# Two transformer blocks on eight cores: the order of dense steps, of copies from PSUM and of the first loads is set anew

## The chip, the cores and the metric

One Trainium2 chip. The batch of 32 sequences is split over 8 cores, four sequences each; the cores work alone, each with its own copy of the weights. The metric is the device time of the slowest core in microseconds (us). Before: 461.09 us, the median of three runs, the lowest 459.89.

## The reference

All in float32. Two blocks follow one another on x of 32 x 100 x 256 with a condition vector (256) and a context of 361 x 192 for each sequence. Cut to what matters:

```python
# block 0 (16 heads of 16)
mod = silu(c) @ W_ada + b_ada                  # shifts and scales for three norms
x = x + attend(qkv of modulate(ln(x)))  @ W_proj + b_proj
ctx = text @ W_ctx + b_ctx
x = x + attend(h2 @ W_q, ctx @ W_k, ctx @ W_v) @ W_out + b_out
x = x + gelu_tanh(h3 @ W_fc1 + b_fc1) @ W_fc2 + b_fc2
# block 1 (16 heads of 64)
x = attn(adaln(x), adaln(x)) + x               # rotary queries and keys
x = attn(adaln(x), ln(context)) + x            # rotary, 361 keys
x = gelu(adaln(x) @ ff_w1 + ff_b1) @ ff_w2 + ff_b2 + x
```

## The kernel before

Each core runs one hand-ordered program for its four sequences (0 to 3), written engine by engine with semaphores. Attention is cut into 160 groups. A group of self attention holds four heads (100 x 400 scores), one of cross attention one head (100 x 361). `Schedule.ORDER` gives the order of the attentions: block 0 self for the four sequences (groups 0 to 15), block 0 cross for sequences 0 to 2 (16 to 63), block 1 self for 0 and 1 (64 to 71), block 0 cross for 3 (72 to 87), block 1 cross 0 (88), block 1 self 2 and 3 (104 to 111), block 1 cross 1, 2 and 3 (112 to 159). Every engine walks the groups in pairs. In iteration n TensorE makes the scores of groups n and n+1 (L1431), transposes the probabilities of n-2 and n-1 (L1445), then the dense steps of slots n and n+1, then the value products of n-4 and n-3 (L1494). VectorE takes the maxima (L1032), ScalarE the exponentials (L986). Scores have two PSUM banks, so a pair of scores waits for the exponentials of the pair before it (`prob_ready`). The transposed probabilities are copied out of PSUM by ScalarE (L996) for the groups in the list `ACT_COPIES`, by VectorE (L1040) for the others.

Everything else is a dense step with a name `kind/block/sequence/index`; `a` stands for sequences 0 and 1 and `b` for 2 and 3. The kinds: `mod0a`, `mod0b`, `mod1` products for the modulation (4 columns each), `foldb` (1 column), `foldk`, `foldv` (256 columns) context weights multiplied together, `hot` a product of a constant tile that nobody reads (L1265), `st` variance, `nm` normalised x (L1140), `t` its transpose (TensorE L1306, eviction by ScalarE L893), `q`, `k`, `v`, `q2`, `ck`, `cv` projections, `qs`, `ks`, `ws` splits of float32 into two parts, `r1`/`r2`, `n1`/`n2` softmax sums spread out and applied, `b1` a bias, `o1`/`o2` output projections (added to x by VectorE, L1171), `bias` x plus a bias row (GpSimd, L796), `f1`, `f2` the MLP, `cst`, `cnm`, `ct` the layernorm of the context and its transpose. In block 1 each `q`, `k`, `q2` and `ck` is evicted by ScalarE (L834), multiplied and shuffled by VectorE (L1105, L1107) and finished by two operations of GpSimd (L774, L775).

The table `TIMETABLE` puts each dense step into a slot, and within a slot in an order. All engines that take part in a step read it: TensorE and ScalarE do a step in its slot; VectorE and GpSimd do their part of a step that ScalarE takes part in one slot later, unless it has a "!". Dense steps rotate over three PSUM banks in TensorE's order, so a step waits for the eviction of the one three before (`free_bank`); `hot` takes a bank too. SP issues the first loads in the order of the list `LOADS` before its first wait, ScalarE's queue loads the condition and x. Only after them SP waits for events of the program and loads block 1's weights.

Of the kernel before, what the change touches and what calls it, by code (L numbers as in the profile page):

```python
# [109 lines left out]
def together(L, s, mlp=False):  # L110
# [28 lines left out]
  10: n1/0/1/0 nm/0/0/1 b1/0/1/0 r1/0/2/0 cv/0/0/0
  11: bias/0/0/1  # L140
  12: o1/0/1/0 st/0/1/1 mod0b v/0/3/0 nm/0/1/1 t/0/a/1
  13: ck/0/0/1! n1/0/2/0 q2/0/a/0!
  14: cv/0/0/1 cv/0/1/0 qs/0/0/0
  17: b1/0/2/0
  19: r1/0/3/0 n1/0/3/0
  20: qs/0/0/1
  21: cv/0/1/1 o1/0/2/0
  22: st/0/2/1 b1/0/3/0
  24: o1/0/3/0 st/0/3/1
  26: qs/0/1/0 ws/1/0/0 bias/0/3/1  # L150
  27: bias/0/1/1
  28: nm/0/3/1 ws/1/0/1 nm/0/2/1
  29: ck/0/1/1
  30: r2/0/0/0 t/0/b/1
  33: q2/0/b/0
  34: n2/0/0/0! b2/0/0/0 qs/0/1/1 bias/0/2/1
  37: o2/0/0/0 st/0/0/2
  38: ws/1/0/2
  39: ws/1/0/3 bias/0/0/2
  40: cv/0/2/0 nm/0/0/2 qs/0/2/0  # L160
  43: ck/0/2/0
  44: ck/0/2/1! ws/1/0/4! ws/1/0/5!
  45: cv/0/2/1 qs/0/2/1 r2/0/1/0
  48: ck/0/3/0!
  50: n2/0/1/0 ws/1/0/6
  51: b2/0/1/0
# [2 lines left out]
  54: cv/0/3/0 nm/0/1/2
  55: t/0/a/2  # L170
  56: f1/0/a/0 bias/0/1/2 f1/0/a/1 f1/0/a/2 f1/0/a/3 f2/0/0/0
  57: f2/0/0/1 ws/1/0/7 f2/0/1/0 st/1/0/0 f2/0/1/1 nm/1/0/0 st/1/1/0
  58: nm/1/1/0
  59: hot/0/1/0 cv/0/3/1 t/1/a/0
  60: k/1/a/0
  61: k/1/a/1! k/1/a/2 q/1/a/0 q/1/a/1!
  62: v/1/1/0 q/1/a/2! k/1/a/3
  63: q/1/a/3
  64: qs/0/3/0
# [1413 lines left out]
```

How the kernel before makes its waits and increments, by code:

```python
        def wait_query_slot(engine, L, s, r):  # L515
            before = query_group(L, s, r) - QUERY_SLOTS
            if before >= 0:
                of_block0 = SEQS * (H // QUERY_HEADS[0])
                L_ = int(before >= of_block0)
                s_, r_ = divmod(before - L_ * of_block0, H // QUERY_HEADS[L_])
                engine.wait_ge(sc_ready, plan.first[L_, "cross", s_] + QUERY_HEADS[L_] * (r_ + 1))
# [100 lines left out]
        def features_done(engine, kind, L, s, p):  # L623
            if L == 0:
                engine.wait_ge(act_done, ACTS["b" + kind[1], L, s, p])
            else:
                engine.wait_ge(dve_done, DVES["n" + kind[1], L, s, p])
# [28 lines left out]
                def load_context0(s):  # L657
                    if s >= 2:
                        sp.wait_ge(dense_ready, max(LIN["cv", 0, s - 2, 1], LIN["ck", 0, s - 2, CW[0] - 1]))
                    load(ctxT[:, s % 2], a["ctxT"][s], f"ctx0_{s}")
# [1 line left out]
                def load_context1(s):  # L663
                    sp.wait_ge(dense_ready, LIN["ct", 1, s - 1, CC - 1] if s else context0_read)
                    whole, rest = MCH[-1]
                    for at_, width in ((0, DC), (DC, REST)):
                        tokens = a["ctx"][s, :, DC - width:DC]
                        load(ctx_in[:, 0:NM - 1, at_:at_ + width], tokens[0:whole].rearrange("(t p) d -> p t d", p=MP), "ctx1")
                        load(ctx_in[0:rest, NM - 1, at_:at_ + width], tokens[whole:M], "ctx1")
```

## Time and profile before

| | |
|---|---|
| runs | 459.89, 461.09, 515.68 us |
| profiled execution | 462.56 us |
| its span, slowest core (3) | 460.5 us |
| spans of the eight cores | 454.7 to 460.5 us |
| TensorE busy | 431.0 us, 94% |
| ScalarE, VectorE, GpSimd busy | 286.7, 283.8, 196.3 us |
| chain that ended last | TensorE 71%, VectorE 10%, ScalarE 8%, GpSimd 4% |
| DMA | 22.65 MB, most of it in the first 34 us |

The busy times say which engine has work nearly all the time; the waits of that engine say when it had not; the granted clock says how fast it was. 460.5 us is core 3's, and the rows below are of that core unless they say otherwise.

### The profile page before, as it was taken

To read this page: it belongs to the slowest core of one execution; us is meant where nothing else is said; L and a number is where in the kernel's file an instruction comes from. 1 tells how busy PE (TensorE), PEld (TensorE's weight loads), DVE (VectorE), ACT (ScalarE), POOL (GpSimd) and SP (SyncE) were. 2 spreads that over 40 slices of the span, in tenths; PEclk is the share of its full clock that TensorE was granted. 3 is DMA by queue.
4 is the path that set the end of the run, shared out by engine and by line. 5 is a ranking of instruction groups with operands and counts; after the bars stand their busy time and mean duration, and the time that the engine had idled before them with its cause. 6 is when DMAs were issued, how large, how long until landed. Compare 5 with 4: busy or idle time off the path is not lost.

```text
span 460.5 us, 10317 instructions; the slowest of 8 cores (454.7 to 460.5 us)
## 1 busy us (share of the span) xinstructions
PE 431.0 (94%) x3544; PEld 344.3 (75%) x3544; DVE 283.8 (62%) x733; ACT 286.7 (62%) x938; POOL 196.3 (43%) x234
## 2 busy tenths in 40 slices
PE   3998899999999896998998999999989999999997
PEld 3886687677678774777786878688778887887786
DVE  2344625667652573586887367578789885858731
ACT  1167855577675644845677465686594679678632
POOL 3102013063520288241866529756528845554210
PEclk9989968899999999999999999999999999999999
DMA  7970000952200000301000050000010000000000
GB/s 196 318 248 11 2 2 22 338 191 59 72 22 0 2 1 0 125 3 34 1 2 1 1 191 27 8 2 2 1 33 1 3 1 1 1 1 1 19 2 19
DMA packets 11062, 22.65 MB, mean 49 GB/s; under 512 B 4016, under 2 KB 7328, under 8 KB 9604
## 3 DMA queue, kind: packets, MB, share of 16 engines
q1 hardware_dynamic: 10448, 21.58, 15.2%
q8 instruction: 30, 0.49, 0.4%
q10 hardware_dynamic: 564, 0.41, 0.3%
q14 instruction: 20, 0.16, 0.1%
HBM read 21.58 MB, written 0.41 MB: 48 GB/s over the span
## 4 chain that ended last, share of the span: by engine, by line
PE 71%; DVE 10%; ACT 8%; issue 4%; POOL 4%; DMA 2%; ACTq 0%; POOLq 0%; DVEq 0%
PE dense L1235 42%; PE score L1431 10%; PE turned L1445 9%; PE features_out L1494 8%; ACT arena L986 5%; DVE arena L1032 2%; POOL arena L775 2%; POOL arena L774 2%; DMA arena<-in_x 2%; DVE arena L1105 1%; PE dense L1306 1%; PE dense L1363 1%; DVE arena L1058 1%; DVE arena L1140 1%; DVE arena L1171 1%
## 5 line engine op out<-in xcount | busy, mean ns | idle before, releaser
L1235 PE MATMUL dense<-arena 128*128 128x200 f32 (+9 forms) x928 | 199.7, 366 | 11.5 <-DMA arena<-in_wada 7.9
L1235 PEld LDWEIGHTS dense<-arena 128*128 128x128 f32 (+4 forms) x928 | 152.8, 191 | 37.6 <-issue 14.6
L986 ACT ACTIVATE arena<-score,arena 100x361 f32<-100x361 f32 (+1 forms) x256 | 113.2, 463 | 46.6 <-DVE arena L1032 46.0
L1032 DVE TENSOR_REDUCE arena<-score 100x1 f32<-100x361 f32 (+1 forms) x160 | 78.9, 534 | 44.7 <-PE score L1431 44.1
L774 POOL TENSOR_TENSOR arena<-arena 128x361 f32<-128x361 f32 (+1 forms) x56 | 60.7, 1084 | 65.1 <-DVE arena L1107 62.6
L1445 PE MATMUL turned<-arena 100*128 100x100 f32 (+2 forms) x512 | 63.4, 262 | 0.0
L1445 PEld LDWEIGHTS turned<-arena 100*128 100x128 f32 (+2 forms) x512 | 49.3, 147 | 18.0 <-issue 16.5
L775 POOL TENSOR_TENSOR arena<-arena 128x361 f32<-128x361 f32 (+1 forms) x56 | 59.8, 1069 | 4.4
L986 ACT ACTIVATION_READ_ACCUMULATOR arena<-score,arena 100x1 f32 x256 | 54.7, 213 | 0.0
L996 ACT COPY arena<-turned 128x300 f32<-128x300 f32 (+1 forms) x77 | 33.0, 428 | 33.4 <-PE turned L1445 33.3
L1494 PE MATMUL features_out<-arena 128*64 128x100 f32 (+5 forms) x1024 | 51.9, 255 | 0.0
L1431 PE MATMUL score<-kc,q_split 64*100 64x362 f32 x384 | 47.7, 353 | 3.4 <-ACT arena L986 2.8
L762 POOL TENSOR_TENSOR arena<-arena 100x1 f32<-100x1 f32 (+1 forms) x28 | 17.6, 629 | 77.3 <-DVE arena L1063 76.6
L1494 PEld LDWEIGHTS features_out<-arena 128*64 128x64 f32 (+5 forms) x1024 | 41.8, 124 | 11.2 <-issue 7.4
L1105 DVE TENSOR_TENSOR arena<-arena 128x361 f32<-128x361 f32 (+1 forms) x56 | 36.4, 649 | 14.6 <-ACT arena L834 13.7
L790 POOL COPY arena<-arena 100x512 f32<-100x512 f32 (+1 forms) x24 | 13.9, 580 | 71.6 <-DVE arena L1053 41.1
L834 ACT ACTIVATE arena<-dense 128x361 f32<-128x361 f32 (+1 forms) x56 | 27.3, 495 | 21.6 <-DVE kc L1184 11.9
L1431 PEld LDWEIGHTS score<-kc,q_split 64*100 64x100 f32 x384 | 26.8, 162 | 18.1 <-ACT arena L986 9.1
L1171 DVE TENSOR_TENSOR arena<-dense,arena 100x256 f32<-100x256 f32 x40 | 16.8, 421 | 35.5 <-PE dense L1235 35.3
L1040 DVE COPY arena<-turned 128x300 f32<-128x300 f32 (+1 forms) x83 | 37.5, 476 | 0.4 <-PE turned L1445 0.2
L1235 PE MATMUL dense<-ctx_split,ck_split 128*128 128x362 f32 x160 | 33.4, 345 | 0.9 <-DVE ctx_split L1155 0.4
L1235 PE MATMUL dense<-cv_split,ctx_split 128*128 128x512 f32 (+1 forms) x120 | 33.1, 409 | 0.0
(73 smaller groups left out, 434.6 us busy)
## 6 DMA issues: line engine op xcount, KB each, us to landing
arena<-in_w_f SPq DMA_DIRECT2D x4, 1024.0 KB, 11.0
arena<-in_ctxT SPq DMA_DIRECT2D x4, 270.8 KB, 9.6
arena<-in_wmod SPq DMA_DIRECT2D x1, 1024.0 KB, 10.8
arena<-in_wada SPq DMA_DIRECT2D x1, 1024.0 KB, 9.8
arena<-in_w_q SPq DMA_DIRECT2D x1, 1024.0 KB, 9.3
arena<-in_w_k SPq DMA_DIRECT2D x1, 1024.0 KB, 11.6
arena<-in_w_v SPq DMA_DIRECT2D x1, 1024.0 KB, 14.6
arena<-in_w_o SPq DMA_DIRECT2D x1, 1024.0 KB, 15.9
```

The costliest lines, as they stand in the source:

```text
L774: then_wait(nc.gpsimd.tensor_tensor(runs, runs, repeat(cos[:, 0:n], shape), ALU.mult))
L775: nc.gpsimd.tensor_tensor(dst, dst, swapped[:, ri % ROPE_SLOTS, 0:reps * n], ALU.add).then_inc(pool_done, 1)
L834: return nc.scalar.activation(dst, dense_bank(step)[:, 0:reps * n], ACT.Copy, scale=SCALE[1] if kind in ("q", "q2") else 1.0)
L986: ins = nc.scalar.activation(prob[:, n % PROBS, k * keys:(k + 1) * keys], score[0:N, n % SCORE_BANKS, k * keys:(k + 1) * keys], ACT.Exp, b ...
L996: nc.scalar.copy(probT[0:p, n % TURNED_PROBS, 0:width], turned[0:p, n % TRANSPOSE_BANKS, 0:width])\
L1032: nc.vector.tensor_reduce(negmax[:, n % PROBS, 0:heads], score[0:N, n % SCORE_BANKS, 0:heads * keys].rearrange("p (h k) -> p h k", h=heads ...
L1040: nc.vector.tensor_copy(probT[0:p, n % TURNED_PROBS, 0:width], turned[0:p, n % TRANSPOSE_BANKS, 0:width])\
L1105: then_wait(nc.vector.tensor_tensor(sw.rearrange("p (r n) -> p r n", n=n), dst.rearrange("p (r n) -> p r n", n=n), repeat(sin[:, 0:n], [P, ...
L1235: mm = nc.tensor.matmul(out_, stationary, moving, start=(n == 0), stop=(n == len(pairs) - 1))
L1431: mm = nc.tensor.matmul(acc, query, key, start=start, stop=stop)
L1445: mm = nc.tensor.transpose(turned[0:mn, n % TRANSPOSE_BANKS, t * N:(t + 1) * N], prob[:, n % PROBS, m0:m0 + mn], ident[0:N, 0:N])
L1494: mm = nc.tensor.matmul(acc, vals, probs, start=start, stop=stop)
```

## The change

Three lists of the class `Schedule` are replaced: the order of SP's first 20 loads, the table of dense steps, and the list of groups whose transposed probabilities ScalarE copies (77 before, 79 now). No instruction's shape changes. Of the four `hot` products three stay: one at the start (slot -1) is gone, one moves from slot 59 to 76, one from 77 to 63, one stays in 77. 89 other dense steps of TensorE are in another slot, most by one to three; many more are in another place within their slot. The slots of `ws`, `st`, `nm`, `bias`, `qs` and `ks` on the other engines move with them. The table is one line longer, so every line below it has a number higher by one in the changed kernel.

```diff
 LOADS = """
-    wada cols factor_ctx ident factor_v factor_k w0_co w0_qk wmod sin w0_v ctx0_0 w0_cq w0_o wada_rest w0_f1
-    w0_f2 rows cos ctx0_1
+    factor_ctx cols ident wada factor_v factor_k w0_qk rows w0_o w0_cq w0_v ctx0_1 cos wmod wada_rest sin
+    ctx0_0 w0_f2 w0_f1 w0_co
 """
...
 TIMETABLE = """
-  -1: silu st/0/1/0 st/0/0/0 nm/0/1/0 mod0a nm/0/0/0 hot/0/2/0 t/0/a/0 foldb st/0/3/0 st/0/2/0 nm/0/3/0 foldv
-      q/0/a/0 k/0/a/0 r1/0/0/0 v/0/0/0 nm/0/2/0
+  -1: st/0/1/0 silu st/0/0/0 nm/0/1/0 nm/0/0/0 st/0/3/0 mod0a t/0/a/0 st/0/2/0 nm/0/2/0 foldb r1/0/0/0 nm/0/3/0
+      bias/0/3/0 bias/0/0/0 q/0/a/0 k/0/a/0 v/0/0/0 bias/0/1/0 t/0/b/0
...
 ACT_COPIES = """
-    0 3 5 7 9 10 16 17 23 25 28 30 36 39 46 48 51 52 53 54 56 57 58 59 60 61 62 63 68 69 70 72 82 83 84 85 86 87
+    3 7 8 9 10 19 22 23 25 27 31 36 37 38 39 45 47 51 53 54 56 57 60 61 65 67 69 71 72 73 74 75 79 81 82 84 85 86
```

TensorE from its first product to the second pair of scores, before:

```order
L1235 MATMUL dense<-arena 128x4 x8
L1265 MATMUL dense<-arena 128x256
L1306 MATMUL dense<-arena 128x100 x4
L1235 MATMUL dense<-arena 128x1 x8
L1235 MATMUL dense<-arena 96x256 x4
L1235 MATMUL dense<-arena 128x200 x8
L1235 MATMUL dense<-arena 100x256 x2
L1431 MATMUL score<-arena 100x100 x8
L1306 MATMUL dense<-arena 128x100 x4
L1235 MATMUL dense<-arena 96x256 x4
L1235 MATMUL dense<-arena 128x4 x16
L1431 MATMUL score<-arena 100x100 x8
```

The same stretch of TensorE in the changed kernel (L1235 has become L1236, and so on):

```order
L1236 MATMUL dense<-arena 128x4 x8
L1307 MATMUL dense<-arena 128x100 x4
L1236 MATMUL dense<-arena 128x1 x8
L1236 MATMUL dense<-arena 128x200 x8
L1236 MATMUL dense<-arena 100x256 x2
L1307 MATMUL dense<-arena 128x100 x4
L1432 MATMUL score<-arena 100x100 x8
L1236 MATMUL dense<-arena 96x256 x4
L1236 MATMUL dense<-arena 128x4 x16
L1432 MATMUL score<-arena 100x100 x8
L1446 MATMUL turned<-arena 100x100 x8
L1236 MATMUL dense<-arena 128x200 x8
```

The products of the constant tile (L1265) are gone. foldv, the first row of 96x256, is no longer ahead of q and k (128x200); the second transposes stand ahead of the first scores instead of behind them; q of sequences 2 and 3 is next to its k.

TensorE behind the first MLP of block 0, from the last transposed group to the next scores; 105x256 is cv/0/3/1, L1306 is t/1/a/0. Before:

```order
L1445 MATMUL turned<-arena 105x100
L1265 MATMUL dense<-arena 128x256
L1235 MATMUL dense<-arena 105x256 x2
L1306 MATMUL dense<-arena 128x100 x4
L1494 MATMUL features_out<-arena 32x100 x12
L1431 MATMUL score<-kc_0_50,q_split 100x362 x6
```

In the changed kernel:

```order
L1446 MATMUL turned<-arena 105x100
L1307 MATMUL dense<-arena 128x100 x4
L1236 MATMUL dense<-arena 105x256 x2
L1495 MATMUL features_out<-arena 32x100 x12
L1432 MATMUL score<-kc_0_50,q_split 100x362 x6
```

The constant product has left, and the transposes of block 1's first input now stand ahead of cv/0/3/1. On ScalarE ws/1/0/7 goes from ahead of both steps to behind them, and with it GpSimd's part.

TensorE at the second MLP of block 0, from f1 (128x200) to t/1/b/0 (L1306); 128x512 and 105x512 are cv/1/0/4 and cv/1/0/5, L1341 is ct/1/1/0. Before:

```order
L1235 MATMUL dense<-arena 128x200 x16
L1235 MATMUL dense<-arena 100x256 x16
L1235 MATMUL dense<-cv_split,ctx_split 128x512 x5
L1235 MATMUL dense<-cv_split,ctx_split 105x512 x5
L1341 MATMUL dense<-arena 128x128 x2
L1341 MATMUL dense<-arena 128x105
L1306 MATMUL dense<-arena 128x100 x4
```

In the changed kernel:

```order
L1236 MATMUL dense<-arena 128x200 x16
L1236 MATMUL dense<-arena 100x256 x16
L1236 MATMUL dense<-cv_split,ctx_split 105x512 x5
L1307 MATMUL dense<-arena 128x100 x4
L1432 MATMUL score<-kc_49,q_split 100x362 x6
```

cv/1/0/4 has gone ahead of the MLP and ct/1/1/0 behind it, so one product step is left between f2 and the transposes. Ahead of the MLP, o2/0/3/0 now stands ahead of its neighbour cv. In block 1's first MLP f1/1/a/2 and ct/1/3/1 change places, and f2/1/0/0 comes directly behind the next scores.

## Rows read from the trace of the kernel before

**Rows 1.** Page, part 1, and the cores' spans with mean granted clock.

```profile
PE 431.0 (94%) x3544; PEld 344.3 (75%) x3544; DVE 283.8 (62%) x733; ACT 286.7 (62%) x938; POOL 196.3 (43%) x234
...
core 3: 460.5 us, clock 0.981
...
core 5: 454.7 us, clock 0.992
```

**Rows 2.** TensorE's waits: for whom, us in total, times, longest.

```profile
PE dense L1235 <- DMA arena<-in_wada: 7.9, 1, 7.9
PE score L1431 <- ACT arena L986: 5.0, 10, 1.0
PE dense L1306 <- DVE arena L1140: 4.6, 5, 1.4
PE score L1431 <- POOL arena L775: 3.9, 2, 2.0
PE dense L1235 <- ACT arena L893: 1.3, 2, 0.7
...
PE dense L1235 <- ACT arena L972: 0.9, 1, 0.9
```

**Rows 3.** Busy us by stretch: PE, PEld, DVE, ACT, POOL, then granted clock, DMA.

```profile
7.80:20.50 12.70, 12.22 (x47) 10.47 (x48) 4.84 (x24) 1.41 (x4) 2.35 (x4) 1.00 1.02 305
...
30.70:34.10 3.40, 3.40 (x27) 3.21 (x27) 2.69 (x13) 0.71 (x3) 0.00 (x0) 0.50 0.48 139
...
61.40:71.70 10.30, 10.30 (x48) 7.77 (x47) 1.54 (x7) 3.12 (x9) 0.00 (x0) 0.50 0.01 2
```

**Rows 4.** Groups by form from 16.8, from 25.4, from 73.0: busy us, mean ns.

```profile
L1235 PE MATMUL dense<-arena 128*96 128x256 f32 x8 | 3.7, 645 | 0.0
...
L1235 PE MATMUL dense<-arena 128*96 128x256 f32 x8 | 1.9, 379 | 0.0
...
L1235 PE MATMUL dense<-arena 96*105 96x256 f32 x4 | 1.0, 380 | 0.0
```

**Rows 5.** Timeline of the start (start us, us), and DMA issues (KB, us to landing).

```profile
7.87 3.55 PE L1235 MATMUL dense<-arena 128*128 128x4 f32 x16 [7.87 <-DMA arena<-in_wada]
11.28 1.20 PE L1265 MATMUL dense<-arena 128*128 128x256 f32 x2
12.88 0.90 PE L1306 MATMUL dense<-arena 100*128 100x100 f32 x4 [0.40 <-DVE arena L1140]
...
2.56 1.33 SPq L655 DMA_DIRECT2D arena<-in_ident  x1
...
arena<-in_ident SPq DMA_DIRECT2D x1, 64.0 KB, 7.6
```

**Rows 6.** Timeline of TensorE, rows with idle time ahead, 36 to 80 us.

```profile
36.55 0.95 PE L1431 MATMUL score<-arena 64*100 64x100 f32 x16 [1.03 <-ACT arena L986]
...
48.63 2.30 PE L1235 MATMUL dense<-arena 128*100 128x256 f32 x8 [0.96 <-ACT arena L856]
...
79.05 0.74 PE L1431 MATMUL score<-kc,q_split 64*100 64x362 f32 x6 [0.54 <-ACT arena L986]
```

**Rows 7.** Timeline around t/1/a/0, and another normalisation of VectorE.

```profile
152.69 1.38 DVE L1140 TENSOR_SCALAR arena<-arena 100x256 f32<-100x256 f32 x1
...
152.66 1.26 POOL L801 TENSOR_TENSOR cv_split<-arena,cv_split 64x512 fp32r<-64x512 f32 x1
...
154.22 0.54 PE L1306 MATMUL dense<-arena 100*128 100x100 f32 x4 [1.19 <-DVE arena L1140]
...
267.62 0.41 DVE L1140 TENSOR_SCALAR arena<-arena 100x256 f32<-100x256 f32 x1
```

**Rows 8.** Timeline of TensorE around the second MLP of block 0.

```profile
249.85 0.54 PE L1306 MATMUL dense<-arena 100*128 100x100 f32 x4 [1.31 <-DVE arena L1140]
...
268.18 0.53 PE L1306 MATMUL dense<-arena 100*128 100x100 f32 x4 [0.27 <-DVE arena L1140]
270.76 1.42 PE L1235 MATMUL dense<-arena 128*128 128x200 f32 x7 [0.71 <-ACT arena L893]
```

More of the change, by code:

```diff
@@ L139 @@
[L139 to L166, printed above, removed]
+   2: q/0/b/0 k/0/b/0
+   4: foldv
+   5: n1/0/0/0
+   7: v/0/1/0 ck/0/1/0 b1/0/0/0
+   8: o1/0/0/0 st/0/0/1 r1/0/1/0 ck/0/0/0!
+  10: r1/0/2/0 v/0/2/0 cv/0/0/0 bias/0/0/1 n1/0/1/0
+  11: nm/0/0/1 b1/0/1/0
+  12: o1/0/1/0 st/0/1/1 qs/0/0/0 nm/0/1/1 r1/0/3/0 mod0b t/0/a/1 v/0/3/0
@@ new lines @@
+  13: ck/0/0/1! q2/0/a/0!
+  14: n1/0/2/0
+  15: cv/0/1/0 b1/0/2/0
+  16: qs/0/0/1 cv/0/0/1
+  19: n1/0/3/0!
+  20: o1/0/2/0 b1/0/3/0
+  23: st/0/2/1
+  24: o1/0/3/0 st/0/3/1 cv/0/1/1
+  25: qs/0/1/0 ws/1/0/0 bias/0/3/1
+  27: nm/0/2/1
+  28: bias/0/1/1 nm/0/3/1
+  29: ck/0/1/1 ws/1/0/1!
+  30: t/0/b/1
+  31: r2/0/0/0
+  33: q2/0/b/0 qs/0/1/1
+  34: n2/0/0/0!
+  35: b2/0/0/0
+  36: bias/0/2/1
+  37: o2/0/0/0
+  38: ws/1/0/2 st/0/0/2
+  39: bias/0/0/2 nm/0/0/2 ck/0/2/0! ws/1/0/3!
+  41: cv/0/2/0
@@ L167 @@
+  44: cv/0/2/1 qs/0/2/0
+  45: ws/1/0/4 ws/1/0/5 ck/0/3/0
+  48: qs/0/2/1
+  49: ck/0/2/1
+  50: n2/0/1/0
+  51: r2/0/1/0 ws/1/0/6 b2/0/1/0
   52: o2/0/1/0
   53: st/0/1/2
[L169 to L179, printed above, removed]
@@ new lines @@
+  61: k/1/a/2 q/1/a/0 q/1/a/1!
+  62: q/1/a/2!
+  63: hot/0/4/0 q/1/a/3 v/1/0/0 k/1/a/3!
+  64: v/1/1/0
+  65: v/1/0/1
+  66: qs/0/3/0 ck/0/3/1 r2/0/2/0
+  67: n2/0/2/0!
+  68: r1/1/0/0 n1/1/0/0! b2/0/2/0
+  69: bias/1/0/0 v/1/1/1 r1/1/0/1
+  70: o1/1/0/0 r1/1/1/0 cst/1/0/0
+  71: r1/1/1/1 bias/1/1/0 n1/1/0/1!
+  72: o2/0/2/0 st/0/2/2 n1/1/1/0
+  73: o1/1/0/1
+  74: cnm/1/0/0
+  75: st/1/0/1 qs/0/3/1 n1/1/1/1! o1/1/1/0 nm/1/0/1
+  76: bias/1/0/1 o1/1/1/1 st/1/1/1 hot/0/1/0
+  77: nm/1/1/1 ct/1/0/0! hot/0/0/0 t/1/a/1 ct/1/0/1
@@ new lines @@
+ 137: f1/1/a/0 f1/1/a/1 ks/1/2/6! f1/1/a/2 ct/1/3/1
+ 138: ks/1/2/7 f2/1/0/0
+ 139: ck/1/3/0! ck/1/3/1
+ 140: qs/1/3/0 cv/1/3/0
+ 141: bias/1/3/1 n2/1/2/0! ks/1/3/0 ck/1/3/2 bias/1/2/1
+ 142: ks/1/3/1 r2/1/2/1
+ 143: cv/1/3/1 f1/1/a/3 ck/1/3/3 ks/1/3/2
+ 144: f2/1/1/0 ck/1/3/4
+ 145: o2/1/2/0 qs/1/3/1! ks/1/3/3
+ 146: n2/1/2/1
+ 147: cv/1/3/2 ks/1/3/4
+ 148: ck/1/3/5 qs/1/3/2!
+ 149: qs/1/3/3! ck/1/3/6!
+ 150: o2/1/2/1 st/1/2/2 ks/1/3/5! r2/1/3/0
+ 151: bias/1/2/2 f2/1/1/1
+ 152: ck/1/3/7 nm/1/2/2 cv/1/3/3 cv/1/3/4
```

175 lines of the change are left out of this document (73 added, 102 removed), and 4 rows, old and new, of the table ACT_COPIES.

## The prediction

> **What bounds the kernel now.** I read the page's first part, then the spans and clocks of the cores, then TensorE's waits, then the start and each long wait in the timeline, and last the order of the instructions against them. The page: TensorE is busy 431.0 of 460.5 us, the next engine 286.7 [rows 1]. Every product of before is also in the changed kernel, less one on the constant tile, so the change can move only four things: when TensorE begins, how long it stands idle after that, how long it runs at the half clock, and the few us after its last product. The tail order is the same in both. TensorE's waits list the idle part: 7.9 us ahead of the first product, then ten waits for exponentials (5.0 us), five for normalised sequences (4.6), two for the rotations of block 1's first queries and keys (3.9), two for the evictions of step t (1.3), one for a gelu bank (0.9), and six smaller ones of 1.0 us or less that I leave out [rows 2]. The cores' spans show the clock part: core 3 took 460.5 us at a mean clock of 0.981, core 5 454.7 us at 0.992 [rows 1]. In core 3 the granted clock is half in 30.7 to 34.1 and in 61.4 to 71.7 us [rows 3]. It must have been half in the first 12 us of work too: the column says 1.00 there, but eight products of 128x256 took 3.7 us ahead of 20.5, and the same eight 1.9 us at 25.4 [rows 4]. So I take 7.87 to 20.5 us as half clock.
>
> The sum is made against the profiled execution, 462.56 us, which is 1.5 us above the median of the runs, 461.09. A measurement of this kernel can hardly tell 2% (9.2 us) from no change.
>
> **The start.** Four things have to land before the first transposes: wada, cols, wctxT and ident. Before, wada was issued first and its products began at 7.87; the last of the four, ident, was issued at 2.56 and took 7.6, so it was there at 10.2 [rows 5]. Now wada is fourth and ident third, with the same bytes in all four. I take 10.2 for wada: mod0a's 3.55 us of products end at about 13.8. They had been followed by a constant product (1.20 us) and 0.40 us of waiting, so that the transposes began at 12.88 [rows 5]; both go, and the transposes begin at 13.8: **+0.9 us** (bounds: 0, if wada is served as early as before; +2.5, if it lands 1.6 us after ident did). The x sequences come through ScalarE's queue as before. The other loads that move (rows, w0_o, w0_cq and ctx0_1 forward; ctx0_0, w0_f1, w0_f2 and w0_co back) all stand on SP's queue ahead of its first wait, and I cost them at nothing. Their cover is that block 0's first output product stands at 48.6 us [rows 6], long after the first burst of loads. If w0_v or ctx0_1 came late instead, the products v or ck of block 0 would stand idle.
>
> **Half clock at the start.** Before, the rise came at the end of foldv, 3.7 us of products with many columns that followed foldb's one-column products. Now foldb is followed by q, k and v; foldv comes four steps later. The rise may come at the same moment, or a stretch of 3.4 us later, the shortest that rows show [rows 3], which costs half of that, 1.7. foldv, which ran at half, now runs at full speed, but q and k take its place. I take **+0.6** (bounds -0.5 and +1.7).
>
> A rule speaks against this edit. In rows, the engine was busy for 10.30 of 10.30 us in 61.4 to 71.7, and still had half the clock; what it had done just before was mod0b, 32 products of four columns. In 30.7 to 34.1 it had just done mod1, which is of the same kind [rows 3]. The Trainium skill, TensorE: Matmul & The Clock Gate, section "What's actually happening", says that the default state is throttled and that activity releases the throttle. By that rule the rise follows the first product, which now comes 2.4 us later, and one product of warm-up is gone. The term would be +1.2 in place of +0.6 and the sum below -2.1 in place of -2.7. The trace speaks for what kind of products run, not for a busy engine alone, so I keep 0.6.
>
> **Waits for exponentials.** In block 0's self attention a pair of groups needs scores, maxima, exponentials and again scores; where the dense work between two pairs is short, TensorE waits. The order now moves dense steps into those gaps. q/0/b (eight products of 128x200) goes from the pair after to the pair ahead of the score at 36.55, whose wait was 1.03 [rows 6]: gone. cv/0/0/1, 1.0 us of products [rows 4], goes between the scores before 79.05, whose wait was 0.54 [rows 6]: gone. The other eight waits, 3.4 us together [rows 2, 6], are of this kind; cv/0/1/1 and ck/0/2/0 are moved to where three of them were, v/0/1/0 and v/0/2/0 even out two more, and two scores lose cover. I take 0.9 of the 3.4. Together **-2.5** (bounds -4 and -1). The wait of the first output product for ScalarE (0.96) [rows 6] gets its step n1 two slots earlier and loses a bias step behind it: half of it, **-0.5** (0 to -1).
>
> **Block 1's first sequences.** Step t/1/a/0 waited 1.19 us at 154.22 for VectorE's normalisation, which took 1.38 us where another one took 0.41; GpSimd's subtraction of ws/1/0/7 ran beside it for 1.26 [rows 7]. ws/1/0/7 is now behind t and cv on ScalarE, so that GpSimd's part comes after: 1.0 us shorter. The normalisation of the other sequence no longer stands ahead of the last f2's addition: another 0.4. So t can begin 1.4 us earlier. But it has lost its cover: cv/0/3/1 (1.0) now stands behind it and the constant product (0.3 at full clock) has gone. The idle time stays near 1 us and what follows begins about 0.4 earlier. The rotations behind it are one chain on GpSimd, and the two scores that wait for it (3.9 us) [rows 2] move with its start: **-0.4** for all (bounds -1.4 and +1.5).
>
> **Block 0's second MLP.** o2/0/3/0 now stands ahead of a cv, and its sequence's variance ahead of two maxima on VectorE. The wait of t/0/b/2, 1.31 [rows 8], should go. Behind the MLP, t/1/b/0 waited 0.27 with two cv and one ct as cover, and the q behind it 0.71, because ScalarE evicted ct ahead of t [rows 8]. Now the cover is one cv and ct comes later: the first wait grows by 1.0, the second goes. Together **-1.0** (-1.9 to +0.7).
>
> **Later.** q2/1/b/0 accounts for the other 0.6 of the 1.3 of evictions of t [rows 2]; ck/1/1/7 is now put ahead of ct, so 0.4 of it goes. f1/1/a/2 waited 0.9 for a gelu [rows 2] because ct/1/3/1 stood ahead and the bank three steps back was another gelu's; now it is ck's bank, evicted before: -0.9. Together **-1.3** (-1.5 to 0).
>
> Copies from PSUM that change between ScalarE and VectorE number 79 in place of 77 on ScalarE; both engines are idle for over a third of the span [rows 1], and I cost that at nothing. What is late next is unknown, since every step moved uncovers another. The waits that rows 2 lists behind the start come to 15.7 us in 20, 0.8 each; I add two new ones, **+1.5**.
>
> Sum: 0.9 + 0.6 - 2.5 - 0.5 - 0.4 - 1.0 - 1.3 + 1.5 = **-2.7 us**. 462.6 becomes 459.9, and the median of the runs 461.1 becomes **458.4**.
>
> **The rivals.**
> 1. Slower: the head is bound by the clock and ScalarE, not by TensorE's order. The place is 10 to 58 us. The rise comes 6.8 us later than at 20.5 (two of the 3.4 us stretches): +3.4 in place of +0.6, or 2.8 more. The eviction of t/0/b/0 now stands on ScalarE ahead of the first exponentials, about 1.0 more, and the evened pairs gain nothing (1.4 given back with the output's 0.5). -2.7 + 5.2 = +2.5: 463.6. It decides once the head's losses pass 2.7. For it: the half clock of 61.4 to 71.7 shows that a stretch can last three times 3.4 us [rows 3]. Against it: at 36.55 TensorE waited over 1 us, a loss that q/0/b fills.
> 2. Slower: the rotation stage is stretched. Copies cp58, cp59, cp62 and cp63 are now VectorE's, beside GpSimd's chain of 16 operations; one collision cost 1.0 at 152.69 [rows 7]. Four of these put both scores 4 us later: +1.3 net, 462.4, and with the bounds of the second MLP 464.
> 3. Clock luck of the slowest core: if the slowest core has the clock of core 5, 5.8 us less than core 3 [rows 1]: 452.6.
> 4. Nothing moves: the waits only change places: 461.
>
> **How the numbers follow.** Chances: forecast 0.50, rival 1 0.21, rival 2 0.10, rival 3 0.11, rival 4 0.08. The forecast's own bounds are about 454.5 to 462.5; adding the first two rivals gives 465.5 at the top, and most of the third 453.5 at the bottom. Faster by over 2% (below 451.9) needs nearly every bound at its good end, or rival 3 with more: 0.08. Slower by over 2% (above 470.3) needs both slower rivals and a new half-clock stretch or a late load: 0.09. Within 2%: 0.83.
>
> **What would show it.** First product of TensorE near 10.2 us and first transposes near 13.8; eight q products of about 3 us in all, then a rise of speed; no wait at the third pair of scores of block 0; ten exponential waits down from 5.0 to about 2.5; a wait of about 1 us at t/1/a/0 with a 0.41 us normalisation ahead; the second of the two rotation waits ending near 181; no wait at t/0/b/2, but 1.3 us at t/1/b/0; none at f1/1/a/2. The forecast is wrong if TensorE's idle time after the start is not below 18 us, or if the sum of half-clock stretches differs from before by over 5 us.

## The result, and the profile after

The changed kernel took 459.3 us (median of 8 runs, 456.8 to 474.8) against 460.5 us for the kernel before, timed beside it (8 runs, 459.0 to 515.7). The ratio is 0.9964, 95% interval 0.9946 to 0.9982: 1.7 us less by the ratio (0.8 to 2.5), which at 2% is no change, and a small gain by the interval. The forecast was 2.7 us less, with a range of 453.5 to 465.5 us.

In some runs here one die or both ran at a mean clock of 0.93 or less, for either kernel; such cores are left out of all that follows, and where a kernel had too few other runs, only spans of cores are given.

Each run lists the span of each core, so I also use the **mean span** of the cores (with its standard error): before 456.7 us (220 cores, 0.1) at a mean clock of 0.9879, the changed kernel 453.9 us (62 cores, 0.3) at 0.9831. That is 2.8 us less for the mean core. The slowest core gains less. One reason is that the cores lie further apart: their standard deviation is 2.0 us, and was 1.4, and the slowest of eight stands 2.7 us above its mean core, where it stood 2.1 above. That is 0.6 of the 1.1 us between 2.8 and 1.7; the other 0.5 lies within the interval of the ratio. The clock gives an estimate of what was paid: a core with a mean clock of 0.9831 stood at half for 3.4% of its span, and lost at most half of that, 453.9 x 0.0169 = 7.7 us, against 456.7 x 0.0121 = 5.5 us before. So by this estimate 5.0 us went out of the mean core, and 2.2 us came back as half clock. (The first stretch, up to the rise near 21 us, is not in the mean clock of either.)

The page's first line and the cores' spans with mean clock, of the changed kernel's profiled execution (459.34 us, slowest core 7), beside [rows 1]:

```profile
PE 431.1 (94%) x3542; PEld 347.1 (76%) x3542; DVE 285.5 (62%) x731; ACT 286.6 (63%) x940; POOL 198.1 (43%) x234
...
core 1: 453.4 us, clock 0.988
...
core 4: 455.4 us, clock 0.977
...
core 7: 457.4 us, clock 0.977
```

The span fell by 3.1 us and the busy time of TensorE did not: it holds more products at half clock. The mean core of this one execution took 455.1 us, 1.3 more than the mean over all runs, so it shows more half clock than is usual; that of the profile of before took 457.4, 0.7 more than over all runs.

TensorE's waits after (for whom, us in total, times, longest), beside [rows 2]:

```profile
PE dense L1236 <- DMA arena<-in_wada: 9.9, 1, 9.9
PE dense L1307 <- DVE arena L1141: 4.3, 3, 1.5
PE score L1432 <- ACT arena L987: 3.8, 8, 1.3
PE score L1432 <- POOL arena L776: 2.9, 2, 1.8
PE dense L1236 <- ACT arena L894: 0.9, 2, 0.6
PE dense L1236 <- ACT arena L857: 0.8, 1, 0.8
```

The wait for the gelu bank is gone; the others shrank. TensorE's idle time behind its first product is 14.0 us for the mean of the eight cores, where it was 18.2.

The start of core 7 (start us, us, idle time in front and its releaser), beside [rows 5]:

```profile
9.92 3.55 PE L1236 MATMUL dense<-arena 128*128 128x4 f32 x16 [9.92 <-DMA arena<-in_wada]
13.32 0.91 PE L1307 MATMUL dense<-arena 100*128 100x100 f32 x4
```

The other rows of the same core with idle time in front, beside [rows 7, 8]: t/1/a/0, t/1/b/0, the scores of group 110, those of group 112, and q2/1/b/0.

```profile
151.23 0.54 PE L1307 MATMUL dense<-arena 100*128 100x100 f32 x4 [1.34 <-DVE arena L1141]
...
265.22 0.53 PE L1307 MATMUL dense<-arena 100*128 100x100 f32 x4 [1.54 <-DVE arena L1141]
...
305.81 0.95 PE L1432 MATMUL score<-arena 64*100 64x100 f32 x16 [1.33 <-ACT arena L987]
...
311.52 0.75 PE L1432 MATMUL score<-kc,q_split 64*100 64x362 f32 x6 [0.75 <-ACT arena L987]
...
340.05 1.59 PE L1236 MATMUL dense<-arena 128*128 128x200 f32 x8 [0.61 <-ACT arena L894]
```

**Where the gain goes.** I took the start of each group's scores in each of the eight cores of both profiles. Group 66 starts 4.4 us earlier than before by the median of the cores, but 3.3 by their mean; group 72 only 1.3 by both. The same stretch in core 4, first the three starts (groups 64, 66, 72) in the changed kernel, then before:

```profile
167.25 0.95 PE L1432 MATMUL score<-arena 64*100 64x100 f32 x16 [0.65 <-POOL arena L776]
...
174.33 1.18 PE L1432 MATMUL score<-arena 64*100 64x100 f32 x16 [2.02 <-POOL arena L776]
...
191.06 0.75 PE L1432 MATMUL score<-kc,q_split 64*100 64x362 f32 x6
```

```profile
170.10 0.95 PE L1431 MATMUL score<-arena 64*100 64x100 f32 x16 [2.01 <-POOL arena L775]
...
177.05 0.95 PE L1431 MATMUL score<-arena 64*100 64x100 f32 x16 [1.89 <-POOL arena L775]
...
190.63 0.58 PE L1431 MATMUL score<-kc,q_split 64*100 64x362 f32 x4
```

From group 66 to 72 it is 16.7 us now and 13.6 before, with no wait in either; the mean of the eight cores is 15.7 and 13.6, so 2.1 us are lost there. Core 4's windows (busy us of PE, PEld, DVE, ACT, POOL, then granted clock, DMA share, GB/s) say why:

```profile
160.00:174.90 14.90, 11.95 (x89) 7.63 (x89) 10.03 (x22) 7.18 (x27) 13.96 (x13) 1.00 0.00 0
174.90:181.70 6.80, 6.80 (x47) 5.11 (x44) 2.20 (x5) 3.88 (x19) 2.74 (x5) 0.50 0.16 34
...
263.70:267.10 3.40, 3.17 (x11) 3.07 (x10) 0.81 (x2) 3.00 (x7) 0.00 (x0) 0.50 1.03 325
```

The granted clock is half for 6.8 us from 174.9, behind the wait of 2.0 us, and for 3.4 us at 263.7, behind the wait of t/1/b/0. In the changed kernel 6 of 8 cores have the first (3.4 or 6.8 us; they take 15.2 or 16.7 us from group 66 to 72, the two others 14.0), and 5 of 8 the second. Before, two cores had 3.4 us near 174, and none had any at 263. Those two lost nothing by it: they too take 13.58 us from group 66 to 72. There it fell behind the first rotation's wait (2.0 us), and the second wait was 0.2 us in these two where it was 1.9 in the other six.

### The profile page after: what moved, and what is told of

Read it like the earlier page. It is cut to its first block, busy times and chain, and to the rows that moved or that the text cites. A ratio compares the mean times of both kernels' runs of the same rounds, so it can differ in the third digit from the quotient of the medians.

```text
span 457.4 us, 10312 instructions; the slowest of 8 cores (453.4 to 457.4 us)
## 1 busy us (share of the span) xinstructions
PE 431.1 (94%) x3542; PEld 347.1 (76%) x3542; DVE 285.5 (62%) x731; ACT 286.6 (63%) x940; POOL 198.1 (43%) x234
## 4 chain that ended last, share of the span: by engine, by line
PE 76%; ACT 8%; DVE 7%; POOL 3%; issue 3%; DMA 2%; SPq 0%; DVEq 0%; ACTq 0%; POOLq 0%
PE dense L1236 45%; PE score L1432 10%; PE turned L1446 10%; PE features_out L1495 8%; ACT arena L987 5%; DVE arena L1106 2%; DMA arena<-in_wada 2%; POOL arena L776 2%; DVE arena L1033 2%; POOL arena L775 1%; PE dense L1307 1%; PE dense L1364 1%; ACT arena L835 1%; DVE arena L1108 1%; ACT arena L894 1%
## 5 line engine op out<-in xcount | busy, mean ns | idle before, releaser
L1236 PE MATMUL dense<-arena 128*128 128x200 f32 (+7 forms) x928 | 203.1, 370 | 12.1 <-DMA arena<-in_wada 9.9
L1236 PEld LDWEIGHTS dense<-arena 128*128 128x128 f32 (+2 forms) x928 | 157.5, 196 | 37.6 <-issue 18.1
L987 ACT ACTIVATION_READ_ACCUMULATOR arena<-score,arena 100x1 f32 x256 | 53.4, 209 | 0.0
L1106 DVE TENSOR_TENSOR arena<-arena 128x361 f32<-128x361 f32 (+1 forms) x56 | 38.0, 679 | 24.4 <-ACT arena L835 22.8
L763 POOL TENSOR_TENSOR arena<-arena 100x1 f32<-100x1 f32 (+1 forms) x28 | 17.5, 626 | 72.3 <-DVE arena L1064 71.8
L835 ACT ACTIVATE arena<-dense 128x361 f32<-128x361 f32 (+1 forms) x56 | 27.4, 494 | 19.2 <-PE dense L1236 12.9
L1172 DVE TENSOR_TENSOR arena<-dense,arena 100x256 f32<-100x256 f32 x40 | 16.8, 420 | 36.1 <-PE dense L1236 36.0
L1041 DVE COPY arena<-turned 128x300 f32<-128x300 f32 (+1 forms) x81 | 36.4, 472 | 0.2 <-PE turned L1446 0.2
L1236 PE MATMUL dense<-cv_split,ctx_split 128*128 128x512 f32 (+1 forms) x120 | 33.6, 411 | 0.0
L1236 PE MATMUL dense<-ctx_split,ck_split 128*128 128x362 f32 x160 | 33.1, 344 | 0.1
## 6 DMA issues: line engine op xcount, KB each, us to landing
arena<-in_ctxT SPq DMA_DIRECT2D x4, 270.8 KB, 7.0
arena<-in_wmod SPq DMA_DIRECT2D x1, 1024.0 KB, 10.2
arena<-in_w_v SPq DMA_DIRECT2D x1, 1024.0 KB, 12.9
```

The source lines that it names most:

```text
L835: return nc.scalar.activation(dst, dense_bank(step)[:, 0:reps * n], ACT.Copy, scale=SCALE[1] if kind in ("q", "q2") else 1.0)
L987: ins = nc.scalar.activation(prob[:, n % PROBS, k * keys:(k + 1) * keys], score[0:N, n % SCORE_BANKS, k * keys:(k + 1) * keys], ACT.Exp, b ...
L1041: nc.vector.tensor_copy(probT[0:p, n % TURNED_PROBS, 0:width], turned[0:p, n % TRANSPOSE_BANKS, 0:width])\
L1106: then_wait(nc.vector.tensor_tensor(sw.rearrange("p (r n) -> p r n", n=n), dst.rearrange("p (r n) -> p r n", n=n), repeat(sin[:, 0:n], [P, ...
L1236: mm = nc.tensor.matmul(out_, stationary, moving, start=(n == 0), stop=(n == len(pairs) - 1))
```

## The experiments

The theories. **A**: each part of the order is worth what its own waits and stretches say, and behind group 60 a part of it loses. **B**: the gain comes from the new start and the loads. **C**: the clock decides: where TensorE gets less rest, half clock comes back. **D**: a wait taken away late only moves.

All kernels mix the two tables at places where both have done the same steps. In the diffs a line like `slots 60 to 111: of before` stands for the rows of the table.

### The head alone

```diff
 LOADS, slots -1 to 11: as changed
-slots 12 and later, ACT_COPIES of these groups: as changed
+slots 12 and later, ACT_COPIES of these groups: of before
```

> The changed kernel's loads and its timetable up to slot 11, with the order of before from slot 12 on. Theory A (the order takes idle time of TensorE away all along, and about 3 us of it are given back in block 1's rotation stage): only the head's part shows. The first product comes near 9.6 us, the wait at the third pair of scores of block 0 is gone, group 12 starts about 1.2 us earlier than before, and the waits behind it are those of before; 459.5 us, ratio 0.998 (0.996 to 1.000). Theory B (what is gained comes from the new start and the loads, the rest changes nothing): the whole gain of the changed kernel, ratio 0.996.

Ratio 1.0008 (0.9985 to 1.0030); mean span 456.6 us (92 cores, 0.2), clock 0.9867, against 456.7. B falls. Alone, the head is worth nothing, less even than A gave it. In its profile group 12 starts 1.5 us earlier than before (mean of the cores), but the way from group 12 to 16 takes 19.6 us against 18.8: the half clock of [rows 3] behind mod0b falls there in both.

### The loads of before

```diff
-    factor_ctx cols ident wada factor_v factor_k w0_qk rows ...
+    wada cols factor_ctx ident factor_v factor_k w0_co w0_qk ...
```

> The changed kernel with the loads in the order of before. Theory A: the first product comes at 7.9 us again in place of 9.6, but the first transposes still need ident, so they begin about 1 us earlier at most, and the time is 0 to 1 us shorter than the changed kernel's: ratio to before 0.995 (0.993 to 0.997). Theory B (the loads carry the gain): the gain is lost, ratio 0.999 or above.

Ratio 0.9971 (0.9953 to 0.9989), mean span 454.0 us (0.3) against 453.9. A had said 0.993 to 0.997 and B 0.999 or more, so B falls, and A's extra 1 us does not come. The first product is back at 6.9 to 8.7 us, and the first transposes now wait 1.4 to 2.9 us and begin at 12.1 to 14.0. VectorE sets them, not wada: they begin 0.15 us behind the end of its second normalisation in all eight cores, as they do in the kernel before. Core 2, VectorE's first operation on x, its second normalisation, and the transposes:

```profile
10.30 0.43 DVE L1059 BATCH_NORM_STATS2 arena<-arena 100x6 f32<-100x256 f32 x1 [1.77 <-DMA arena<-in_x]
...
12.74 0.41 DVE L1141 TENSOR_SCALAR arena<-arena 100x256 f32<-100x256 f32 x1 [0.45 <-POOL arena L763]
...
13.30 0.90 PE L1307 MATMUL dense<-arena 100*128 100x100 f32 x4 [2.85 <-DVE arena L1141]
```

In the changed kernel (core 7) x is there earlier:

```profile
8.04 0.43 DVE L1059 BATCH_NORM_STATS2 arena<-arena 100x6 f32<-100x256 f32 x1 [1.55 <-DMA arena<-in_x]
```

VectorE begins on x at 10.1 us here and at 9.6 in the kernel before, but at 7.4 in the changed kernel (means of the cores). So with wada ahead TensorE has wada early and x late, and with wada fourth it is the other way round. The order of the loads costs and brings nothing.

### Slots 60 to 111 of before

```diff
-slots 60 to 111 and their ACT_COPIES: as changed
+slots 60 to 111 and their ACT_COPIES: of before
```

> The changed kernel with slots 60 to 111 (block 1's first sequences, rotations, self attention and block 0's second MLP) in the order of before. Theory A: groups 64 to 66 start about 4.4 us earlier than before, as in the changed kernel, and the 3 us given back behind them stay: group 72 starts 4 us earlier, and the waits of 1.3 and 0.75 us at groups 110 and 112 are those of before; but the waits of before at the second MLP of block 0 come back (1.3 us and 0.7): ratio 0.992 (0.989 to 0.995). Theory C (the 3 us are lost to TensorE's clock, which falls to half whenever the two rotation waits come after a stretch without a rest, whatever the order there): the half clock at 174 to 180 us stays in most cores, and the ratio is that of the changed kernel or worse, 0.996 to 1.000.

Ratio 0.9931 (0.9907 to 0.9955), mean span 453.0 us (48 cores, 0.2) against 453.9 for the changed kernel. From group 66 to 72 it is 13.58 us again in all eight cores. As A has it, the changed part loses; of the 4.4 us that A gave group 66, 2.9 came. But the mean clock stays at 0.9837, and that is C's half: seven of eight cores have 3.4 us of half clock between 167 and 174 us. Core 1's window and its starts of groups 64, 66 and 72:

```profile
170.60:174.00 3.40, 3.40 (x6) 1.15 (x6) 1.65 (x5) 3.20 (x18) 3.17 (x4) 0.50 0.00 0
```

```profile
169.06 0.95 PE L1433 MATMUL score<-arena 64*100 64x100 f32 x16 [1.99 <-POOL arena L777]
...
176.00 0.95 PE L1433 MATMUL score<-arena 64*100 64x100 f32 x16 [0.19 <-POOL arena L777]
...
189.61 0.74 PE L1433 MATMUL score<-kc,q_split 64*100 64x362 f32 x6
```

Here the half clock costs nothing: the slow v products fill time in which TensorE would have waited for the second rotation anyway, and the wait is 0.19 us where it was 1.89. It begins behind the first rotation's wait of 2.0 us (group 64), and the second wait is there to take it. In the changed order the first wait is 0.65 or 1.1 us and the second 1.8 to 2.0: the half clock begins behind the second, on work that others wait for.

### Fourteen more constant products

```diff
-  63: hot/0/4/0 q/1/a/3 v/1/0/0 k/1/a/3!
+  63: hot/0/0/0 q/1/a/3 v/1/0/0 k/1/a/3! hot/0/5/0 hot/0/4/0 hot/0/3/0
-  65: v/1/0/1
+  65: v/1/0/1 hot/0/11/0 hot/0/10/0 hot/0/9/0 hot/0/8/0 hot/0/7/0 hot/0/6/0
-  97: t/1/b/0 cnm/1/1/0
+  97: hot/0/16/0 hot/0/15/0 hot/0/14/0 hot/0/13/0 hot/0/12/0 t/1/b/0 cnm/1/1/0
```

> The changed kernel with 14 more products on the constant tile: three at the end of slot 63 and six at the end of slot 65, where TensorE waits 1.1 and 1.8 us for the rotations of block 1's first sequences, and five ahead of t/1/b/0, where it waits 1.5 us. Each is 0.3 us at full clock, so they fill these waits and add at most 0.5 us. Theory C: the granted clock no longer falls to half at 174 to 180 us and at 263 us, which gives back half of about 5 us: 2 us less than the changed kernel, ratio to before 0.992 (0.990 to 0.995). Theory A (the order is what loses it): the half-clock stretches may go or stay, group 72 still starts only 1.3 us earlier than before, and the ratio is 0.996 to 0.999.

Ratio 0.9974 (0.9953 to 0.9995), mean span 454.3 us (88 cores, 0.2). C was right on the clock and wrong on the time. No core has half clock between 160 and 182 us nor at 263, and the mean clock rose from 0.9831 to 0.9875, worth 2.0 us by the estimate above. But one constant product takes 0.43 us in a row of them, not 0.3, and there were more than the waits held: the stretches up to groups 64, 66 and 98 grew by 0.4, 0.7 and 0.5 us. Core 4, where no wait is left at groups 64 and 66:

```profile
168.30 0.95 PE L1432 MATMUL score<-arena 64*100 64x100 f32 x16
175.97 0.95 PE L1432 MATMUL score<-arena 64*100 64x100 f32 x16
...
189.99 0.75 PE L1432 MATMUL score<-kc,q_split 64*100 64x362 f32 x6
```

From 66 to 72 it is 14.0 us. So of the 3.1 us that core 4 had lost there, 2.7 were the clock, and 0.4 are the changed order itself.

### A mix with a mistake of mine

```diff
-slots 60 to 79, 97 to 111: as changed
+slots 60 to 79, 97 to 111: of before
+  97: ct/1/1/0 t/1/b/0 ks/1/0/7 cnm/1/1/0
```

> The changed kernel with slots 60 to 79 and 97 to 111 in the order of before, and slots 80 to 96 as changed (where o2/0/3/0 stands one slot earlier and the wait of 1.3 us at t/0/b/2 is gone). With slots 60 to 111 all of before the ratio was 0.9931, against 0.9964 for the changed kernel. Theory A (each part of the order is worth what its own waits say): groups 72 to 98 take 2.1 us less than before, as in the changed kernel, and groups 98 to 112 take 2.5 us less than in it; a wait of about 1.0 us at t/1/b/0 costs 0.7 of that; ratio 0.989 to 0.991. Theory C (what a stretch gains in idle time comes back as half clock in the next one): TensorE, with fewer waits, goes to the half clock at 263 us or near it, and the ratio is 0.993 or above.

No ratio; 12 cores are left, 455.9 us (0.8). The mix put cnm/1/1/0, which ct/1/1/0 reads, behind it, and TensorE waited for it (core 1, whose long stretch at half clock begins only at 270.8 us):

```profile
259.26 0.84 PE L1343 MATMUL dense<-arena 128*128 128x128 f32 x3 [2.95 <-DVE arena L1151]
```

So it does not answer its question. What it shows is ahead of the mistake: groups 88 to 96 take 18.8 us in cores 0 to 3, as in the changed kernel, against 19.7 before.

### The head of before, the tail alone, the stage alone

```diff
 first:  LOADS, slots -1 to 11 of before; 12 to 59 as changed; 60 to 111 of before; 112 and later as changed
 second: the kernel before, slots 112 and later as changed
 third:  the kernel before, slots 60 to 111 as changed
```

> Slots up to 11 and the loads of before, slots 12 to 59 as changed, 60 to 111 of before, the rest as changed. It differs from the kernel of ratio 0.9931 by the head alone. Since the changed head alone gave 1.0008, Theory A (the head's order is worth nothing or little, its two half-clock stretches included) expects 0.992 to 0.995. Theory B (the head gains its 1.2 us up to group 12 when the order behind it is the changed one) expects 0.9955 or above.

> The kernel before with slots 112 and later as changed. Theory A: the wait of 0.9 us at f1/1/a/2 is gone and the evictions near it come earlier, about 1.5 to 2.0 us in all: ratio 0.9965 (0.995 to 0.998). Theory D (the end is set elsewhere, and a wait taken away late moves to the next one): 0.999 or above.

> The kernel before with slots 60 to 111 as changed, nothing else. Theory A (this part of the order loses more than it gains, by the waits of 1.5 us at t/1/b/0, 1.3 at group 110 and 0.8 at group 112 and by the half clock around 174 and 263 us): 1.5 us more than before, ratio 1.003 (1.001 to 1.005), with the half clock at 174 us in most cores. Theory C (the half clock comes only since the order in front of it leaves TensorE no rest): no more half clock at 174 us than before, and ratio 0.998 to 1.000, since the wait at t/0/b/2 is gone.

No ratios; spans of the cores that are left, beside 456.0 us (44 cores, 0.2) for the kernel before in the same set. First: 453.2 us (36 cores, 0.3), against 453.0 with the changed head. But these two were not timed in the same set: each against the kernel before of its own set, they are 2.8 and 3.7 us less, so behind this order the head is worth 0.2 to 0.9 us (0.4), and that it is worth nothing is shown only for the head alone. Second: 454.5 us (32 cores, 0.2), 1.5 less than before in the same set, 2.2 less than before in the first set. The tail takes 120.2 us from group 112 to 158 in place of 122.0, equal in all cores to 0.1: A holds, D falls. The difference between first and second, 1.3 us (0.3), is what slots 12 to 59 are worth. Third: 456.8 us, but from 12 cores (0.7), so it does not tell A from C. In its profile two of the four cores left had half clock at 179.

### The cover of t/1/a/0 again

```diff
-  58: nm/1/1/0 t/1/a/0
-  59: cv/0/3/1 ws/1/0/7!
+  58: nm/1/1/0
+  59: hot/0/0/0 cv/0/3/1 t/1/a/0 ws/1/0/7!
```

> The changed kernel, with one constant product and cv/0/3/1 ahead of t/1/a/0 again, and ws/1/0/7 behind it. Theory A (a wait is worth its cover): the wait of 1.35 us at t/1/a/0 shrinks to 0.4 or less, and block 1's rotations begin 0.9 us earlier, so the mean span of the cores falls by 0.9 us, clock unchanged: ratio 0.9945 (0.9925 to 0.9965). Theory C (the half clock at 174 to 180 us hangs on what TensorE did in the 25 us ahead of it, this wait above all): it is gone from most cores, another 2 us: ratio 0.990 (0.988 to 0.992).

Mean span 453.4 us (38 cores, 0.4), 0.5 less than the changed kernel, within its error. Core 1, from t/1/a/0 to group 66:

```profile
148.01 0.53 PE L1307 MATMUL dense<-arena 100*128 100x100 f32 x4
...
151.45 7.00 PE L1236 MATMUL dense<-arena 128*128 128x200 f32 x40 [0.40 <-ACT arena L894]
...
168.35 0.95 PE L1432 MATMUL score<-arena 64*100 64x100 f32 x16 [0.64 <-POOL arena L776]
...
175.43 0.95 PE L1432 MATMUL score<-arena 64*100 64x100 f32 x16 [2.01 <-POOL arena L776]
```

The wait of 1.35 us is gone, but k waits 0.40 for the eviction of t: groups 58 to 64 take 23.1 us in place of 23.5. The clock still falls at 173.6 and 176.5 in the two cores, so it does not hang on the wait at t/1/a/0. What stands right ahead of it in both is the wait of 2.0 us at group 66.

### Slots 60 to 79, and slots 97 to 111, of before

```diff
 first:
-slots 60 to 79: as changed
+slots 60 to 79: of before
 second:
-slots 97 to 111: as changed
+slots 97 to 111: of before, with cnm/1/1/0 ahead in slot 92
```

> The changed kernel with slots 60 to 79 alone in the order of before (block 1's first queries, keys and rotations). Theory A (the 2 us between groups 66 and 72 are lost by the half clock that falls on work here, while in the order of before it falls on the wait for the rotations): the half clock comes at 167 to 171 us, groups 66 to 72 take 13.6 us in place of 15.6, groups 98 to 112 still take 46 us or more, and the ratio lies between the changed kernel's 0.9964 and 0.9931: 0.994 (0.992 to 0.996). Rival (the loss is all in slots 97 to 111): 0.9964.

> The changed kernel with slots 97 to 111 alone in the order of before (block 1's second sequences and rotations; cnm/1/1/0 stays ahead of ct/1/1/0). Theory A: groups 98 to 112 take 44.4 us in place of 46.8, of which a longer wait at t/1/b/0 takes 0.7 back; the half clock at 174 us stays in most cores, that at 263 us may go; ratio 0.9935 (0.991 to 0.996). Rival (the loss is all at groups 66 to 72): 0.9964.

First: mean span 454.3 us (14 cores, 0.8). From group 66 to 72 13.58 us in all four cores that are left, groups 98 to 112 46.1 us, both as A says, and the second rotation's wait is 0.2 to 0.4 us. The half clock begins at 167.2 to 173.2 us, in two cores later than A's 171. But groups 72 to 88 take 37.0 us in place of 36.0, so over groups 58 to 88 it is 81.3 us against 82.1 (in the changed kernel's one profile, which has more half clock than usual). The changed slots 60 to 79 lose at one place about what they gain at the next.

Second: 452.4 us (26 cores, 0.5), 1.5 less than the changed kernel. Groups 98 to 112 take 43.9 us in place of 46.8. Core 1:

```profile
262.26 0.54 PE L1306 MATMUL dense<-arena 100*128 100x100 f32 x4 [1.22 <-DVE arena L1140]
264.39 8.72 PE L1235 MATMUL dense<-arena 128*128 128x200 f32 x44 [0.24 <-ACT arena L893]
...
301.75 0.95 PE L1431 MATMUL score<-arena 64*100 64x100 f32 x16 [0.54 <-ACT arena L986]
```

Group 110 waits 0.54 us and not 1.33, group 112 does not wait where it waited 0.75, t/1/b/0 waits 1.22 where it waited 1.54. These are 1.9 us of every core. The rest is the half clock at 263, which in the changed kernel cost 1.5 us in five of eight cores, and which none of these four shows. The loss of 1.5 us (0.6) for slots 97 to 111 alone is no smaller than that of all of 60 to 111 (0.9, 0.3): what the changed slots 60 to 111 lose in sum, they lose in 97 to 111.

### What paid, together

```diff
 slots 97 to 111: of before, cnm/1/1/0 in slot 92
-  58: nm/1/1/0 t/1/a/0
-  59: cv/0/3/1 ws/1/0/7!
+  58: nm/1/1/0
+  59: hot/0/0/0 cv/0/3/1 t/1/a/0 ws/1/0/7!
...
-  65: v/1/0/1
+  65: v/1/0/1 hot/0/2/0 hot/0/3/0 hot/0/4/0 hot/0/5/0
```

> The changed kernel with slots 97 to 111 in the order of before, one constant product and cv/0/3/1 ahead of t/1/a/0 with ws/1/0/7 behind it, and four constant products (0.43 us each) at the end of slot 65, where TensorE waits 2.0 us for the second rotation. Theory A (each stretch is worth what it took in the runs so far): groups 98 to 112 take 43.9 us in place of 46.8, groups 58 to 64 0.4 less; if the four products keep the clock up, groups 66 to 72 take 14.0 us in every core in place of 14.0 to 16.7; mean span of the cores 450.5 to 452 us against 456.7 for before, ratio 0.988 (0.985 to 0.991). Theory C (time gained as work without a rest comes back as half clock elsewhere): new half-clock stretches near 205 or 263 us, mean clock 0.983 or below, and a ratio of 0.991 or above.

454.4 us against 460.3: **ratio 0.9875 (0.9840 to 0.9909)**, mean span 450.4 us (48 cores, 0.2), clock 0.9886. It beats both kernels, though at 2% it is still no change, and A's ratio came; the mean span lies 0.1 below A's range. Of A's parts, groups 98 to 112 take 43.9 us in seven cores of eight, 66 to 72 14.0 in all; groups 58 to 64 take 23.4, 0.2 less where A said 0.4. No half clock came at 205 us, and one at 263, so C falls. Its waits (slowest core, 5):

```profile
PE dense L1306 <- DVE arena L1140: 2.8, 3, 1.4
PE score L1431 <- ACT arena L986: 2.5, 8, 0.5
PE dense L1235 <- ACT arena L893: 1.2, 3, 0.6
PE score L1431 <- POOL arena L775: 1.1, 1, 1.1
```

Core 4 from the constant products on (groups 66 and 72 are the second and third row), and its window:

```profile
173.03 1.97 PE L1265 MATMUL dense<-arena 128*128 128x256 f32 x8
174.99 0.95 PE L1431 MATMUL score<-arena 64*100 64x100 f32 x16
...
188.98 0.75 PE L1431 MATMUL score<-kc,q_split 64*100 64x362 f32 x6
```

```profile
160.00:183.00 23.00, 21.64 (x173) 1.00 0.16 49
```

(The columns of this window: PE alone, clock, DMA share, GB/s.) Four constant products fill the wait of 2.0 us exactly; from group 64 to 66 it is 6.9 us, no more than before. The granted clock is 1.00, in all eight cores, and 66 to 72 take 14.0 us in each. One core of eight still has 3.4 us of half clock at 263.

## Why the prediction was near, and where it failed

The forecast of 2.7 us less stands against 1.7 by the ratio and 2.8 for the mean core. Below that, errors of both signs cancel: the idle time was nearly right in sum, the clock was not.

- **Idle time of TensorE**, the six terms of waits: -2.5 - 0.5 - 0.4 - 1.0 - 1.3 + 1.5 = -4.2 us; in the two profiles it is 18.2 and 14.0, also -4.2. But 0.7 of this is the wait ahead of the first transposes, which the term of the start had already taken; like for like it is -3.5. Its parts follow, as means of the eight cores where nothing else is said.
- **The head** (+0.9 and +0.6, and of the waits -1.0 for q/0/b and -0.5 for b1): 0.0 in sum, measured -0.1 by the mean span. By its parts it was not so good: the first product came at 9.3 to 9.9 us and not 10.2, the transposes at 12.7 to 13.3 and not 13.8 (median of the cores 12.85, and 12.7 before; means 12.9 and 12.6), so the start cost 0.15 to 0.4 and not 0.9. I had put mod0a's 3.55 us behind a wada at 10.2, and it was there at 9.5. The step "x comes as before" was wrong too: VectorE begins on x 2.1 us earlier with the new loads, which took away what held the first transposes before (its second normalisation, 0.15 us ahead of them), so that only wada was left. The wait of the first output product, -0.5, hardly moved: 0.96 before, 0.83 now. Rival 1 did not come: the clock rose at 20.4 to 23.4 us, before at 20.2 to 22.2 (means 21.5 and 20.8). With the first product 2.3 us later (means 9.5 and 7.3) TensorE works 1.5 us less at the low speed ahead of the rise, and this I had not set against the later start. By the rule of the Trainium skill, TensorE: Matmul & The Clock Gate, section "What's actually happening", the rise follows the first product and this term was +1.2 in place of +0.6. The rise came 0.7 us later where the first product came 2.3 later, and in the kernel with the loads of before it came at 21.6 us with the first product back at 7.7, so the trace does not bear that out.
- **Waits for exponentials**, -2.5: the idle time ahead of scores, without the two rotations and groups 110 and 112, went from 4.7 to 2.5 us, -2.1. Slots 12 to 59 as a whole, where most of the other -1.5 lay, are worth -1.3 by the spans.
- **Block 1's first sequences**, -0.4: t/1/a/0 waits 1.34 ("about 1" was said), the first rotation 0.8 in place of 2.0, the second 1.9 in place of 1.5, -0.3 in all. What was missing is the half clock behind the second rotation wait. The step named "two scores move with its start" took the stretch behind them as fixed; it is 13.6 to 16.7 us by the clock.
- **Second MLP**, -1.0: the wait of t/0/b/2 is gone and groups 88 to 98 take 1.1 us less, t/1/b/0 waits 1.54 (1.3 said), and 0.25 of the 0.7 behind it is left, so the waits there fell by 0.5 to 0.7 in place of 1.0. But the price of its lost cover does not end there: half clock follows it in most cores of that profile.
- **Later**, -1.3: the tail brought 1.5 to 2.2 by the spans and 1.8 by its stretch, of which 1.0 to 1.2 is idle time. f1/1/a/2 waits no more; q2/1/b/0 still waits 0.61, so the 0.4 for it was wrong.
- **Two new waits**, +1.5: groups 110 and 112, 0.79 and 0.75 more: 1.54. Their number and size came from a mean; that they met is luck as much as method, and they stand at two scores, which I had not named.
- **The clock** is the step that failed. The sum had 0.6 us for it, all at the start. The granted clock cost about 2.2 us more than before, at places (174 and 263 us) that no term named: 66 to 72 takes 1.6 us more than the 14.0 at full clock in the mean of the cores, 98 to 112 1.0 more than its 45.8. The start made it good in part: +1.5 was counted for it ahead of the waits, and it cost nothing. The prediction's own sign, half-clock sums that differ by over 5 us, did not quite show: the mean of the eight cores is 17.5 us against 12.8.
- The step from the mean core to the median of runs was not there at all. A wider spread of cores costs the slowest of eight 0.6 of the 1.1 us between 2.8 and 1.7.
- Rival 2 (VectorE's copies stretch the rotations) does not show: group 66 starts 3.3 us earlier in the mean core. But the copies moved with their slots in every kernel here, so what they alone are worth is not shown. Rivals 3 and 4 are out by the spans.
- The forecast's own bounds, 454.5 to 462.5, stand without a working; with every term at its end the sum gives 452.3 to 468.0.

Which order does what can be counted over all profiles, the two kernels with constant products in this wait apart. Between 165 and 182 us, with slots 12 to 59 in the order of before, 6 of 26 cores have the half clock; with the changed slots 12 to 59, 32 of 38. In all 38 it begins 0.3 to 1.9 us behind the end of a rotation wait of 1.8 to 2.0 us. With the rotations in the order of before that is the first wait, and 66 to 72 takes 13.6 us in every core all the same (19 cores with the half clock); with the changed rotations it is the second, and it takes 15.1 to 16.7 (19 cores). So slots 12 to 59 make the fall likely, and the order of the rotations sets whether it costs.

What stays open: why the same wait of 2.0 us is followed by half clock so much more often behind the changed slots 12 to 59. Filling it with products left none in 16 cores of 16 (the two kernels with constant products there), so with the wait filled it did not come; what the order ahead adds is not known.
